# Running sums by adding DMAs, more subtractions on GpSimd, and new orders in an eight-core convolution-attention kernel

### What does this kernel compute?

```python
# layer 0: x is (4, 128, 64, 64); every score of one pixel against 4096 pixels
e1 = conv1x1(gn(x), w1, b1, a1).reshape(N, -1, HW)      # 64 channels
e2 = conv1x1(gn(x), w2, b2, a2).reshape(N, -1, HW)
asm = conv1x1(gn(x), wa, ba, aa).reshape(N, C, HW)
score = softmax(einsum('nci,ncj->nij', e1, e2), axis=2)
x = x + einsum('nij,ncj->nci', score, asm)
# layer 1, first half: additive attention over earlier tokens
f, g = einsum('bih,ha->bia', ln(t), W1[:h]), einsum('bjh,ha->bja', ln(t), W1[h:])
s = einsum('bija,a->bij', tanh(f[:, :, None] + g[:, None] + b1), w2) + b2
e = exp(s) * tril(ones, -1)
t = t + einsum('bij,bjh->bih', e / (sum(e, -1) + 1e-10), ln(t))
# layer 1, second half: gate over 64 experts, top 8 tokens each, two matmuls per expert, scatter-add
```

### What does the change do?

- The running sum of exponentials of a block (D, 64 blocks: 59 additions and 5 opening copies) is a DMA that GpSimd issues, with addition at its destination, in place of a GpSimd instruction.
- In 14 of the 16 query groups, 2 to 6 leading units (56 of 128 in all) no longer feed the sum matmuls. DMAs add their exponentials (512 KB each) into one buffer, and the last unit of the group runs the sum matmuls once over it. A score slot is free only when its DMA has landed as well.
- Subtractions: 59 on GpSimd and 69 on VectorE (48 and 80 before). Copies on ScalarE: 72 (78 before).
- Groups whose key part VectorE adds: 2, 0, 3, 2, 4, 4 of 4 by window (4, 1, 2, 2, 3, 4 before). The window whose count goes from 3 to 4 has 24 blocks of 1024 queries; over all blocks 36 groups go to this form and 16 leave it.
- The key part (L5) runs as column tiles of 32 instead of eight whole-array matmuls.
- The scheduler's ranks are a table by kind and by stage, with a penalty for a switch of tiling; all engines' orders are new.

```diff
-ADDED = (4, 1, 2, 2, 3, 4)
+ADDED = (2, 0, 3, 2, 4, 4)
...
+COPIED_BY = ('AAVAAVAA', 'VAAVVVAA', 'AAVVVAVA', 'AAAAVVVA', 'VVVAAVVV', 'AAVAAVAA', 'AVVAAAVV', 'AVVVAAAV', 'AAAVAAVV', 'VAVAAAVV', 'AVVAAAVA', 'VAVVVAVV', 'AVAAAVAA', 'AVVAAAVV', 'AAAVAAVA', 'VAAAVAVA')
+SUBTRACTED_BY = ('GGGGGGGV', 'VGGVVGGV', 'VGVGVVGV', 'VGVVGGGV', 'VGGVGVGG', 'VVVVVVVG', 'VVVVVGVG', 'GVVVGGGV', 'VVVVGGVV', 'VVVVGGVG', 'VVGVGGGV', 'GVGVGGVG', 'GGVGGVVV', 'VGVVVVVV', 'GGVGGGVG', 'GVGVVVGG')
+SUMMED_BY = ('PPPPPPPP', 'DDPPPPPP', 'DDPPPPPP', 'DDDDPPPP', 'DDDDDDPP', 'DDDDDPPP', 'DDDDDDPP', 'PPPPPPPP', 'DDDDDPPP', 'DDDDPPPP', 'DDPPPPPP', 'DDDDPPPP', 'DDPPPPPP', 'DDDDDDPP', 'DDDDPPPP', 'DDDDPPPP')
...
-RANK = {"TR": 0.57, "C": 2.35, "QK": 0, "PV": 3.81, "T": 2.7, "Z": 0.51, "EX": 3.09, "D": 1.93, "Ev": 1.65, "CP": 0, "SUB": 6.32, "Eq": 2.44, "L": 3.74, "F1": 1.95}
...
-        T1, T2 = CV[:, 0:CHUNK], CV[:, CHUNK:2 * CHUNK]
+        T1, T2 = CV[:, 0:CHUNK], RV[:, :]
         RM = CV[:, 2 * CHUNK:4 * CHUNK].rearrange("p (u q) -> p u q", u=2)
         NUM = CV[:, :].rearrange("p (h x) -> p h x", h=2)[:, :, 0:2 * QW]
         RG, DM = CV[:, 6 * CHUNK:6 * CHUNK + QW], CV[:, 6 * CHUNK + QW:7 * CHUNK]
+        SUMS = CV[:, :].rearrange("p (h x) -> p h x", h=2)[:, :, 2 * QW:4 * QW]
...
+        def score_slot_free(eng, P):
+
+            if P >= NRING:
+                eng.wait_ge(s_pv, P - NRING + 1)
+                if summed_by_dma(P - NRING):
+                    eng.wait_ge(s_sp1, 16 * (dma_sums_before(P - NRING) + 1))
...
-                    pool.tensor_copy(dst, src).then_inc(s_ds, 1)
+                    pool.wait_ge(s_ds, 16 * n)
+                    pool.dma_start(dst, src).then_inc(s_ds, 16)
                 else:
-                    pool.wait_ge(s_ds, n)
-                    pool.tensor_tensor(dst, dst, src, ALU.add).then_inc(s_ds, 1)
+                    pool.wait_ge(s_ds, 16 * n)
+                    pool.dma_start(dst, src, accum_op=ALU.add).then_inc(s_ds, 16)
...
+                less = NMB[:, q % 2, None, :].to_broadcast([128, 4, QW])
+                if subtracted_by(P) == "D":
+                    pool.dma_start(z, less, accum_op=ALU.add).then_inc(s_sd[P % NRING], 16)
+                else:
+                    pool.tensor_tensor(z, z, less, ALU.add).then_inc(s_sg, 1)
+
+            def SUM(P):
+                q = P // UPQ
+                before = dma_sums_before(P)
+                pool.wait_ge(s_pe, P + 1)
+                if before == dma_sums_before(q * UPQ):
+
+                    if q:
+                        pool.wait_ge(s_pv, q * UPQ)
+                    pool.dma_start(SUMS, scores(P)).then_inc(s_sp1, 16)
+                else:
+                    pool.wait_ge(s_sp1, 16 * before)
+                    pool.dma_start(SUMS, scores(P), accum_op=ALU.add).then_inc(s_sp1, 16)
...
-                    columns(PS[:, 6, 0:QW], VT[:, 4 * p + 2 * i + u, :], scores(P)[:, u, QW * i:QW * i + QW],
+                    last = columns(PS[:, 6, 0:QW], VT[:, 4 * p + 2 * i + u, :], scores(P)[:, u, QW * i:QW * i + QW],
                             start=(p == 0 and u + i == 0), stop=(p == UPQ - 1 and u + i == 2))
 
-                for j, (u, i) in enumerate(parts):
-                    last = mm(PS[32 * j:32 * j + 32, 6, QW:2 * QW], ONES[:, 0:32], scores(P)[:, u, QW * i:QW * i + QW],
-                              start=False, stop=(p == UPQ - 1), skip_group_check=True)
+                def sums(z, stop):
+                    for j, (u, i) in enumerate(parts):
+                        last = mm(PS[32 * j:32 * j + 32, 6, QW:2 * QW], ONES[:, 0:32], z[:, u, QW * i:QW * i + QW],
+                                  start=False, stop=stop, skip_group_check=True)
+                    return last
+
+                end = p == UPQ - 1
+                by_dma = dma_sums_before((q + 1) * UPQ)
+                by_dma = by_dma if by_dma > dma_sums_before(q * UPQ) else 0
+                if not summed_by_dma(P):
+                    last = sums(scores(P), end and not by_dma)
+                if end and by_dma:
+                    pe.wait_ge(s_sp1, 16 * by_dma)
+                    last = sums(SUMS, True)
                 last.then_inc(s_pv, 1)
...
-                for r in range(KEYS):
-                    last = mm(y[:, 0:CHUNK // KEYS], w1b[:, r, :], XC[:, r:CHUNK:KEYS], start=(r == 0), stop=(r == KEYS - 1))
+                for half in range(2):
+                    for j in range(4):
+                        r, h = 2 * j + half, slice(32 * j, 32 * j + 32)
+                        last = mm(y[h, 0:CHUNK // KEYS], w1b[:, r, h], XC[:, r:CHUNK:KEYS], start=(half == 0), stop=(half == 1),
+                                  skip_group_check=True)
...
-                held = [at["sg", P] for P in range((q - 2) * UPQ, (q - 1) * UPQ) if not sub_on_vector(P)] if q >= 2 else []
-                if held:
-                    dve.wait_ge(s_sg, max(held))
+                if q >= 2:
+                    dve.wait_ge(s_pv, UPQ * (q - 1))
                 v.tensor_copy(NMB[:, q % 2, :], y[:, 0:QW]).then_inc(s_wf, 1)
```

More of the change, by code:

```diff
@@ L127, in conv_before, with subtracted_by, summed_by_dma, dma_sums_before @@
     return max((i for i in range(max(0, P - 2), P) if conv_bank(i) == conv_bank(P)), default=None)
-def sub_on_vector(P):
-    return P % UPQ in SUB_V[P // (2 * UPQ)]
 def copy_on_scalar(P):
-    return P % UPQ in CP_A[P // (2 * UPQ)]
-SUB_V = ((1, 3, 4, 5, 6), (4, 5), (1, 3, 4, 7), (0, 1, 2, 3, 5, 7), (1, 2, 3, 5, 6), (0, 1, 2, 3, 5, 6, 7), (1, 2, 3, 4, 5, 7), (0, 2, 4, 5, 6))
-CP_A = ((0, 1, 3, 4, 5, 6, 7), (1, 2, 3, 4, 6, 7), (0, 1, 7), (0, 2, 4, 5, 6, 7), (3,), (0, 2, 4, 6, 7), (0, 2, 4, 7), (0, 1, 2, 3, 4, 5, 7))
+    return COPIED_BY[P // UPQ][P % UPQ] == "A"
+def subtracted_by(P):
+    return SUBTRACTED_BY[P // UPQ][P % UPQ]
+def summed_by_dma(P):
+    return SUMMED_BY[P // UPQ][P % UPQ] == "D"
+def dma_sums_before(P):
+    return sum(1 for i in range(P) if summed_by_dma(i))
+def pri(kind, i):
+    return RANK[kind][i]
+def segment(n):
+    return n // SEGMENT
+SEGMENT = 8
+SWITCH = 0.9
+COPIED_BY = ('AAVAAVAA', 'VAAVVVAA', 'AAVVVAVA', 'AAAAVVVA', 'VVVAAVVV', 'AAVAAVAA', 'AVVAAAVV', 'AVVVAAAV', 'AAAVAAVV', 'VAVAAAVV', 'AVVAAAVA', 'VAVVVAVV', 'AVAAAVAA', 'AVVAAAVV', 'AAAVAAVA', 'VAAAVAVA')
+SUBTRACTED_BY = ('GGGGGGGV', 'VGGVVGGV', 'VGVGVVGV', 'VGVVGGGV', 'VGGVGVGG', 'VVVVVVVG', 'VVVVVGVG', 'GVVVGGGV', 'VVVVGGVV', 'VVVVGGVG', 'VVGVGGGV', 'GVGVGGVG', 'GGVGGVVV', 'VGVVVVVV', 'GGVGGGVG', 'GVGVVVGG')
+SUMMED_BY = ('PPPPPPPP', 'DDPPPPPP', 'DDPPPPPP', 'DDDDPPPP', 'DDDDDDPP', 'DDDDDPPP', 'DDDDDDPP', 'PPPPPPPP', 'DDDDDPPP', 'DDDDPPPP', 'DDPPPPPP', 'DDDDPPPP', 'DDPPPPPP', 'DDDDDDPP', 'DDDDPPPP', 'DDDDPPPP')
 PE_PACE = 1.05
 EARLY_PACE = 1.2
-LATE = {"PE": 0.2, "DVE": 0.08, "ACT": 0.1, "POOL": 0.05, "SP": 0.0}
+LATE = {"PE": 0.2, "DVE": 0.08, "ACT": 0.1, "POOL": 0.05, "SP": 0.0, "DMA": 0.0}
 SPAN = {("PE", "QK"): 1.064, ("PE", "PV"): 2.16, ("DVE", "MX"): 1.131, ("ACT", "EX"): 0.947, ("DVE", "X0"): 1.06,
@@ L177, in __init__ @@
         self.stages, self.ring = {}, {}
-        self.taken = {e: [] for e in ("PE", "ACT", "DVE", "POOL", "SP")}
+        self.taken = {e: [] for e in ("PE", "ACT", "DVE", "POOL", "SP", "DMA")}
         self.n, self.at = {}, {}
@@ L196, in shares, with by_dma @@
             return me[1] in ("Z", "SUB", "K", "X0", "Ea", "Ev", "Eq", "FAd")
-        return me[0] == "POOL"
+        return me[0] == "POOL" and me[1] in ("SUB", "L1", "g1", "G3") and not self.by_dma(me)
+    def by_dma(self, me):
+        return me[1] == "SUB" and subtracted_by(me[2]) == "D"
     def tiled(self, key):
@@ L236, in lay_out @@
                         t = max(t, min(open_at[x] for x in free))
-                    options.append((max(t, now), self.stages[me][2], order[me], t, me))
+                    place = self.stages[me][2]
+                    if e == "PE" and self.tiled(me[1:]) != tiling:
+                        place += SWITCH
+                    options.append((max(t, now), place, order[me], t, me))
                 if not options:
@@ L260, in lay_out @@
                     span += self.DRAIN
-            if e == "POOL":
+            if e == "POOL" and self.shares(me):
                 port[e] = at + span
@@ L296, in count_events @@
                 self.mark("cv", key[1])
+            elif key[0] == "SUB":
+                self.mark("sv", key[1])
             if key[0] in self.FILL:
@@ L306, in count_events @@
         for key in self.taken["POOL"]:
-            if key[0] == "SUB":
+            if key[0] == "SUB" and subtracted_by(key[1]) == "G":
                 self.mark("sg", key[1])
@@ L321, in sub @@
     def sub(P):
-        return ("DVE" if sub_on_vector(P) else "POOL", "SUB", P)
+        return ("DVE" if subtracted_by(P) == "V" else "POOL", "SUB", P)
     def copied(P):
@@ L342, in plan @@
                 for k in range(SLOTS):
-                    z = put("DVE", "Z", (R, k), 0.13 + 0.521e-3 * w, behind if k == 0 else [z], RANK["Z"] + HOLD[x.w])
```

(80 more changed lines are left out.)

15 lines of the change are left out of this document (5 added, 10 removed), and 2 rows, old and new, of the table SPAN.

### Where does the old version spend its time?

One profiled execution on the slowest core, in us unless ns is written; L12 is line 12 of the kernel. 1 busy time (PEld: TensorE's weight loads), 2 busy tenths in 40 slices (PEclk: granted clock), 3 DMA queues, 4 the chain that ended last, 5 costly groups with the idle time before them and its releaser, 6 DMA issues. The chain is left out here.

```text
span 1605.1 us, 33899 instructions; the slowest of 8 cores (1566.6 to 1605.1 us)
## 1 busy us (share of the span) xinstructions
PE 1355.3 (84%) x14688; PEld 568.7 (35%) x14688; DVE 1267.5 (79%) x2074; ACT 1279.8 (80%) x1025; POOL 259.7 (16%) x139
## 2 busy tenths in 40 slices
PE   4688989999999999999999998766877777777877
PEld 2344445344334433333333332222322222222344
DVE  6986976489998886988898888878877777767851
ACT  3353633999999999888988889999999999999800
POOL 1113332022222211121231312220000000000000
PEclk9998878899999998788998778997999999999988
DMA  3000000000000000000000060001000000000185
GB/s 97 1 2 21 2 8 21 17 6 9 1 22 9 21 2 2 15 14 2 2 15 1 2 197 13 1 21 46 1 1 1 1 1 27 1 1 1 43 301 149
DMA packets 10564, 44.05 MB, mean 27 GB/s; under 512 B 1200, under 2 KB 1200, under 8 KB 6960
## 3 DMA queue, kind: packets, MB, share of 16 engines
q1 hardware_dynamic: 10256, 41.36, 8.1%
q10 hardware_dynamic: 160, 0.52, 0.1%
HBM read 36.64 MB, written 5.24 MB: 26 GB/s over the span
## 5 line engine op out<-in xcount | busy, mean ns | idle before, releaser
L1374 DVE TENSOR_SCALAR nh_slots_and_score_slots<-_query_part_then_e_twice,key_part 128x1024 f32<-128x1024 f32 (+17 forms) x1072 | 665.8, 677 | 158.5 <-PE ps L1065 158.0
L974 ACT ACTIVATE nh_slots_and_score_slots<-nh_slots_and_score_slots 128x4096 f32<-128x4096 f32 (+15 forms) x268 | 707.9, 2709 | 36.2 <-DVE nh_slots_and_score_slots L1374 36.0
L1065 PE MATMUL ps<-nh_slots_and_score_slots,packed 128*32 128x512 f32 (+3 forms) x4352 | 528.4, 592 | 126.3 <-ACT nh_slots_and_score_slots L974 110.9
L1065 PEld LDWEIGHTS ps<-nh_slots_and_score_slots,packed 128*32 128x32 f32 x4352 | 119.4, 113 | 411.0 <-ACT nh_slots_and_score_slots L974 212.9
L980 ACT ACTIVATE nh_slots_and_score_slots<-_query_part_then_e_twice,key_part 128x512 f32<-128x512 f32 (+19 forms) x400 | 261.3, 709 | 2.5 <-PE ps L1065 2.5
L1047 PE MATMUL ps<-nh_slots_and_score_slots,asm_tokens 128*32 128x256 f32 x2816 | 187.1, 411 | 10.0 <-ACT nh_slots_and_score_slots L1005 10.0
L928 POOL TENSOR_TENSOR context_and_exp_sums<-context_and_exp_sums,exp_scores 128x512 f32<-128x512 f32 (+7 forms) x59 | 100.6, 1705 | 521.8 <-ACT exp_scores L991 372.3
L1111 PE MATMUL ps<-_query_part_then_e_twice,e_even_and_odd_blocks 64*64 64x256 f32 x2048 | 150.8, 413 | 24.1 <-DVE conv_small_buffers L1408 18.6
L1047 PE MATMUL ps<-exp_scores,normed_tokens 128*32 128x512 f32 (+3 forms) x1152 | 140.3, 591 | 17.3 <-DVE exp_scores L1350 15.6
L1005 ACT ACTIVATE nh_slots_and_score_slots<-nh_slots_and_score_slots 128x1024 f32<-128x1024 f32 x88 | 92.0, 1051 | 70.0 <-DVE nh_slots_and_score_slots L1440 38.4
L1047 PEld LDWEIGHTS ps<-nh_slots_and_score_slots,asm_tokens 128*32 128x32 f32 x2816 | 93.1, 117 | 106.8 <-issue 37.3
(11 more groups left out here) (179 smaller groups left out, 1179.4 us busy)
## 6 DMA issues: line engine op xcount, KB each, us to landing
nh_slots_and_score_slots<-in_up_w SPq DMA_DIRECT2D x7, 1024.0 KB, 9.6
y_scratch<-residual_chunks SPq DMA_DIRECT2D x16, 256.0 KB, 2.0
residual_chunks<-y_scratch SPq DMA_DIRECT2D x15, 256.0 KB, 2.9
_query_part_then_e_twice<-in_up_w SPq DMA_DIRECT2D x3, 1024.0 KB, 14.1
_query_part_then_e_twice<-in_x SPq DMA_DIRECT2D x4, 512.0 KB, 7.9
residual_chunks<-in_x SPq DMA_DIRECT2D x8, 256.0 KB, 3.5
more_score_slots<-in_up_w SPq DMA_DIRECT2D x2, 1024.0 KB, 8.1
conv_small_buffers<-in_up_w SPq DMA_DIRECT2D x2, 1024.0 KB, 8.3
```

The source lines that it names most:

```text
L974: nc.scalar.activation(z, z, ACT.Tanh).then_inc(s_th, 1)
L1065: last = mm(PS[32 * k:32 * k + 32, blk.bank + h, lo - CHUNK * h:hi - CHUNK * h], w2k[:, g, :], tanh_slots(R)[:, k, lo:hi], start=(g == 0), ...
L1374: last = v.tensor_scalar(tanh_slots(R)[:, k, q:blk.width], query_part(CHUNK * blk.c + q, CHUNK * blk.c + blk.width), KB[:, kg:kg + 1], Non ...
```

### What were the times without the change?

| what | value |
|---|---|
| median of three runs | 1590.31 us |
| span of the profiled execution (slowest core) | 1605.1 us |
| spans of the eight cores | 1566.6 to 1605.1 us |
| TensorE busy | 1355.3 us (84%) |
| VectorE busy | 1267.5 us (79%) |
| ScalarE busy | 1279.8 us (80%) |
| GpSimd busy | 259.7 us (16%) |
| L1195, key part matmuls, busy | 18.4 us, x128 |
| L1005, exponentials of the units, idle before them | 88.6 us |
| L997, copies of scores on ScalarE | x78, about 1018 ns each |
| DMA issue of 256 KB (y_scratch to residual_chunks) to landing | 2.9 us |

### What happened to the run time?

Change in run time: +1.8%.

The kernel after takes a median of 1621.65 us over four runs against 1591.16 us for the kernel before, which ran once more. Their ratio is 1.0181 with a 95% interval of 1.0146 to 1.0217, and on a second chip it was 1.0138 (1.0075 to 1.0201). It is slower, on both. The profiled span is 1615.1 us, TensorE is busy for 1317.7 us (38 less), ScalarE for 1262.2 us (18 less), VectorE for 1304.7 us (37 more) and GpSimd for 322.0 us.

The account below looks back on a forecast made before the run. TensorE was taken to set the pace up to about 1000 us, later ScalarE alone. Savings of 37 and 29 us, partly overlapping and partly taken back by VectorE and waits, netted 32: 1590 - 32 = 1558 us, range 1530 to 1590.

Parts of the forecast that it names:

- 37 us off TensorE: TensorE, up to about 1000 us: 28 us of sum matmuls and 9 us of the key part were to go.
- 29 us off ScalarE: ScalarE, which alone sets the pace later: 23 us from 24 wide groups and 6 us from six copies fewer.
- took VectorE as even: VectorE: up to 97 us of additions and 7 us of copies more, 16 us of subtractions less, expected to cancel roughly.
- landing times of 8 to 10 us: Strongest way to slower: 512 KB adding DMAs land late, up to six filling a query group; slower by over 0.5% had 0.12.
- The 1610 us: Total time if slow adding DMAs made the last unit and the score slots wait, at 2 us per group.
- 2 us a group: Cost per query group if adding DMAs land late and the last unit and score slots wait.
- the 28 us of sum matmuls: TensorE: 56 units drop their sum matmuls, 14 groups redo them once, 42 x 0.66 us go, or less where overlapped.
- The 23 us of ScalarE: ScalarE: one tanh of 3.62 us replaces four biased ones of 4.58 us in 24 wide groups, giving back 23 us.
- relief from GpSimd: VectorE's 1.009 us additions were taken as slowed by GpSimd, which loses 100.6 us of running sums to DMAs.
- 9 were expected: TensorE: the key part in column tiles was to halve its 18.4 us, 9 us more off.

### Why was the prediction wrong?

The forecast was 1558 us, 32 us less than before, with a range of 1530 to 1590 us; measured were 1621.65 us, 1.8% more than before by the ratio. The forecast added 37 us off TensorE and 29 us off ScalarE, took VectorE as even, and counted about half of that sum.

**What made it slower: holds.** This is the main cause. After the change GpSimd issues DMAs between its subtractions. A VectorE instruction that begins while such an issue runs can be held until the whole chain of GpSimd work behind it ends: 12.2 us for an addition that takes 0.74 us, where the longest before was 2.9 us. Five of over 5 us stood between 200 and 860 us. Making each subtraction behind an issue wait first for VectorE, with no other change, took the ratio to before from 1.0138 (1.0075 to 1.0201) to 1.0037 (0.9977 to 1.0098) on one chip, each beside the kernel before: 16 us. The two intervals overlap a little, but the fastest core of each run says the same: a median of 1581.4 us without the waits, 1560.9 us with them and 1556 to 1557 us before. That is most of the loss. With no DMA issued by GpSimd, no VectorE instruction passed 3.4 us. The prediction had no such term: it looked for the danger in landing times of 8 to 10 us, and 512 KB landed in 5.2 us. (The 1610 us that it gave for this danger does not follow from its 2 us a group either: 14 groups make 28 us, so 1618 us from 1590 or 1586 us from 1558.) The Trainium skill, SBUF — State Buffer, section "Who interferes with whom", says that when VectorE runs in a mode that takes their shared pair of ports, whoever of VectorE and GpSimd issues first gets it "for the whole instruction" and the other blocks, and that a VectorE instruction with two inputs in SBUF contends with a GpSimd instruction that reads SBUF. Between GpSimd computations alone the trace before agrees, with no VectorE instruction over 3.4 us, and none over 2.4 us in a chain of six that lasted 14.0 us; behind a DMA issue the hold ran over several instructions, and there the measurement decides.

**The path of TensorE.** The step "TensorE sets the pace, so the 28 us of sum matmuls come off" failed. It was read from 188 of 200 us busy. The matmuls did go: the sums fell from 85.1 to 56.0 us busy, the key part's from 18.4 to 5.2 us, and TensorE was 38 us less busy. But with the extra waits in place, putting all unit sums back on TensorE gave 1.0005 (0.9926 to 1.0084) against 1.0037: that they had left gained nothing. Putting them back took the fastest core from 1560.9 to 1557.3 us with the waits and from 1581.4 to 1565.7 us without, so much of what the holds cost came with the issues of the unit sums. TensorE, VectorE and ScalarE were each 91 to 94% busy between 400 and 600 us, and such a share does not tell which of them the path runs through.

**The 23 us of ScalarE.** Moving 24 wide groups to the form in which VectorE adds the key part was priced rightly (3.62 us for one tanh of four slots, after as before), but gained nothing that shows: with the waits and those groups back on ScalarE, core 7 took 1562.2 us, against 1560.8 us. ScalarE's whole busy time fell by 18 us, not 29. VectorE paid with 96 more additions, and was 97.02 of 100 us busy between 700 and 800 us. The prediction said that VectorE would break even by relief from GpSimd; it ended 37 us busier, 1304.7 us, and the waits took 18 us of that away.

**What was right.** That the running sums leave GpSimd is worth much. Put back as GpSimd instructions, the kernel took 1.0360 times the time of before, where the unchanged one took 1.0138: some 35 us, and as much on the fastest core (1616.4 against 1581.4 us). The order was planned for short issues, so it may be less in an order made for GpSimd's sums. The prediction counted it only as relief that cancels VectorE's new load, and this term was sized too small.

**What stays open.** With all sums on the engines, the new orders, tables and key part took 1.0337 (1.0222 to 1.0453) of before. The key part in column tiles takes 13 us less of TensorE, where 9 were expected, but what it is worth in time was not measured alone. How much of the 3.4% is the order, the larger share of additions or the 59 subtractions was not separated. The extra waits also shift the subtractions in time, and what that is worth beside the shorter holds was not separated either. With most of the holds gone the change as a whole is level with before: the DMAs give back what the rest costs.

### What carries over to other kernels?

Before putting a DMA issue on GpSimd between its own computations, look at which VectorE instructions run beside it, and leave VectorE a turn after each issue, by a wait if need be: here waits alone gave back 16 us. Read the longest instruction of a line beside its median: a few holds of 10 us vanish in a mean (that of VectorE's additions fell from 677 to 655 ns) and can undo a change. Where three engines are each over 90% busy, price a removal by putting the work back in one kernel with the order kept, before counting it as gain.

### What did the runs show of the hardware?

- A VectorE instruction that began inside a GpSimd DMA issue with a subtraction right behind it lasted until the chain of GpSimd work ended: 10.5 us at 213.8 us, 8.6 at 366.8, 5.7 at 561.5, 9.8 at 611.8 and 12.2 at 842.6 on core 0, and most of them with like lengths on the other seven cores and on the second chip. The first began 0.14 us after the subtraction behind the issue had. One of 4.4 us at 694.1 us began 1.5 us into a subtraction that another issue and another subtraction followed, and lasted until the end of those. With chains of GpSimd computations alone, before and with no DMA issued by GpSimd, no such instruction passed 3.4 us. Not each one that begins so is held: a subtraction that began at 182.41 us, 0.06 us after an issue, took 1.21 us, and with the extra waits an addition that began at 831.93 us, 0.53 us after one, took 0.74 us. What tells them apart, and what in the chip does this, was not tried.
- An issue of an adding DMA kept GpSimd busy for 1051 ns (running sums), against 1705 ns on average for the sum as an instruction; 512 KB added from SBUF to SBUF landed 5.2 us after the issue.
